# Squares of a head computed five heads ahead instead of four, in front of a wait on ScalarE

**Trace summary.** One profiled execution on the slowest core, in us unless ns is written; L12 is line 12 of the kernel. 1 busy time (PEld: TensorE's weight loads), 2 busy tenths in 40 slices (PEclk: granted clock), 3 DMA queues, 4 the chain that ended last, 5 costly groups with the idle time before them and its releaser, 6 DMA issues.

```text
span 591.4 us, 11446 instructions
## 1 busy us (share of the span) xinstructions
PE 537.9 (91%) x3836; PEld 413.4 (70%) x3867; DVE 439.6 (74%) x1014; ACT 311.8 (53%) x948; POOL 255.6 (43%) x343
## 2 busy tenths in 40 slices
PE   0899899969999979789999998899999999999996
PEld 0677678638989955457677877678777888875554
DVE  4799997797565427699689899998678764457764
ACT  2711212512556545347779755677765775435542
POOL 3867882176656606523147536684444331000000
PEclk9999998898999999889999999999999999999999
DMA  7993001633877754501011000010000000000011
GB/s 217 358 310 90 33 22 45 168 108 100 229 237 225 197 140 125 167 0 51 1 30 35 10 1 10 28 37 2 1 2 0 2 1 2 1 0 19 28 37 62
DMA packets 41776, 46.27 MB, mean 78 GB/s; under 512 B 13038, under 2 KB 34872, under 8 KB 41720
## 3 DMA queue, kind: packets, MB, share of 16 engines
q1 hardware_dynamic: 37512, 34.66, 18.8%
q0 software_dynamic: 3792, 10.36, 7.2%
q10 hardware_dynamic: 416, 0.53, 0.4%
HBM read 33.06 MB, written 12.48 MB: 77 GB/s over the span
## 4 chain that ended last, share of the span: by engine, by line
PE 68%; DVE 19%; ACT 6%; issue 4%; DMA 4%; DVEq 0%; ACTq 0%
PE PS L955 7%; PE PS L838 7%; PE PS L694 6%; PE PS L1036 5%; PE PS L926 4%; PE PS L935 4%; PE PS L892 3%; PE PS L890 3%; PE PS L946 3%; PE PS L846 3%; PE PS L1050 3%; PE PS L909 3%; PE PS L713 2%; DVE WE L1549 2%; ACT WE L616 2%
## 5 line engine op out<-in xcount | busy, mean ns | idle before, releaser
L616 ACT ACTIVATE WE<-PS,R 128x128 f32<-128x128 f32 x256 | 90.0, 377 | 74.0 <-DVE R L1668 73.8
L1265 POOL TENSOR_TENSOR WE<-WE 64x512 f32<-64x512 f32 x22 | 37.0, 1680 | 77.0 <-PE PS L926 55.8
L694 PE MATMUL PS<-AR 128*128 128x336 f32 (+1 forms) x192 | 51.4, 419 | 18.9 <-DMA AR<-Z 14.3
L1229 POOL DMA_INDIRECT XN<-Xn,tok x47 | 45.2, 962 | 31.8 <-PE PS L822 26.2
L694 PEld LDWEIGHTS PS<-AR 128*128 128x128 f32 x192 | 36.3, 196 | 30.4 <-issue 21.0
L616 ACT ACTIVATION_READ_ACCUMULATOR WE<-PS,R 128x1 f32 x256 | 55.1, 215 | 0.0
L1180 POOL TENSOR_TENSOR AR<-CT 128x224 f32<-128x224 f32 (+6 forms) x105 | 47.3, 489 | 11.4 <-PE PS L694 11.4
L838 PE MATMUL PS<-XN,CW 128*128 128x128 f32 x376 | 50.7, 278 | 1.4 <-issue 0.6
L926 PE MATMUL PS<-AR,WE 128*128 128x128 f32 x352 | 46.4, 275 | 4.3 <-ACT WE L616 2.2
L838 PEld LDWEIGHTS PS<-XN,CW 128*128 128x128 f32 x376 | 45.7, 191 | 3.6 <-DVE CW L1488 1.9
L1668 DVE TENSOR_REDUCE R<-PS 128x4 f32<-128x512 f32 x64 | 41.1, 683 | 9.0 <-PE PS L909 8.3
(11 more groups left out here) (218 smaller groups left out, 1263.2 us busy)
## 6 DMA issues: line engine op xcount, KB each, us to landing
YG<-XN SPq DMA_DIRECT2D x47, 128.0 KB
X<-in_x SPq DMA_DIRECT2D x4, 512.0 KB, 6.6
AR<-Z SPq DMA_DIRECT2D x4, 512.0 KB, 9.6
WE<-in_Wd SPq DMA_DIRECT2D x1, 2048.0 KB, 13.2
Xn<-XN SPq DMA_DIRECT2D x16, 128.0 KB, 1.7
AR<-in_Wo SPq DMA_DIRECT2D x1, 2048.0 KB, 10.4
Xm<-X SPq DMA_DIRECT2D x32, 64.0 KB
X<-Xm SPq DMA_DIRECT2D x8, 256.0 KB
```

The lines of the kernel that those rows point to most:

```text
L616: ins = nc.scalar.activation(P[:, u % 2, i, :], bank(a)[:, b * 128:(b + 1) * 128], ACT.Exp, bias=nm[:, u % 2, i:i + 1], accum_out=rs[:, u ...
L694: ins = mm(dst, T[:, h, (lo - k) * 128:(lo - k + 1) * 128], kv[:, h % 2, k, n0:n0 + n], start=(k == 0), stop=(k == lo))
L1229: pool.indirect_dma_start(out=xg[:, n % 4, :], out_offset=None, in_=Xn, in_offset=bass.IndirectOffsetOnAxis(ap=tok[:, n:n + 1], axis=0)).t ...
```

**Old kernel.**

| what | before |
|---|---|
| median of three runs | 592.71 us |
| the profiled execution, its own time | 593.26 us |
| its span, first to last instruction | 591.4 us |
| TensorE (PE) busy | 537.9 us, 91% |
| VectorE (DVE) busy | 439.6 us, 74% |
| ScalarE (ACT) busy | 311.8 us, 53% |
| GpSimd (POOL) busy | 255.6 us, 43% |
| in 60 to 80 us: PE, DVE, ACT, POOL busy of 20 us | 18.07, 18.84, 4.71, 17.08 |
| granted TensorE clock in 60 to 80 us, in 100 to 120 us | 1.00, 0.84 |

**Computes.**

```python
def _L0_xattn_ref(k, v, q, ssm_kernel, D, head_dim):     # k = v = context, q = layernorm(x)
    B, HD, L = k.shape
    H = HD // head_dim                                   # 16 heads of 8 rows, L = 256
    ...
    kv = jnp.einsum('bhil,bhjl->bijhl', k_, v_)
    kv_f = jnp.fft.rfft(kv, n=fft_size)
    kernel_f = jnp.fft.rfft(ssm_kernel, n=fft_size)
    y = jnp.fft.irfft(kv_f * kernel_f, n=fft_size)[..., :L]
    out = y + kv * D[None, None, None, :, None]
    out = jnp.einsum('bijhl,bhil->bjhl', out, q_)
    ...
x = x + jnp.tanh(g_xattn[0]) * _L0_xattn_ref(ctx_2048, ctx_2048, _layernorm(x, axis=-1), ...)
x = x + jnp.tanh(g_ffn[0]) * _L0_ffn_ref(_layernorm(x, axis=-1), ...)
```

**Patch.** In ScalarE's loop over the tiles, the squares of head t + 5 instead of head t + 4 are made at the top of turn t; those of head 4 are made in turn 0 too. The wait inside `squares` (the convolution of two heads before) goes with them.

```diff
             for t in range(NT):
-                if t + 4 < NT:
-                    squares(t + 4)
+                if t == 0:
+                    squares(4)
+                if t + 5 < NT:
+                    squares(t + 5)
                 if t < NT - 2:
                     act.wait_ge(s.rstd2, t + 1)
                     normalise(t, s.xn2)
```

**Outcome.** Run time went down by 0.69%.

The changed kernel took 588.60 us (median of 20 runs, 585.02 to 594.10) against 592.66 us before (20 runs, 588.99 to 597.29). The ratio is 0.9931 with a 95% interval of 0.9910 to 0.9951: 4.1 us less, between 2.9 and 5.3 (592.66 times one minus the ratio).

A forecast was written before the change was run, and what follows sets the result against it. The prediction took VectorE's 9.06 us a pair to bound the heads: of 4.5 us of gaps at most 3.4 come back, 2.8 after allowing for GpSimd. 592.7 - 2.8 = 589.9 us, between 587.2 and 592.5.

The forecast's parts named there:

- What the gap was: Ahead of every second convolution: TensorE's 0.96 us waits for that head's squares, held behind ScalarE's 6.41 us wait for GpSimd's shift.
- Why it repeated: In the loop of heads: the gap stands ahead of every second convolution, five times in the chain, 4.5 us together.
- What limits afterwards: In the heads: VectorE, at 4.53 us a head or 9.06 a pair, lets at most 3.4 us come back.
- GpSimd as the next limit: In the heads: GpSimd, with 1.06 us idle a pair, may limit next and keep a part, leaving 2.8 us.
- The total: Whole kernel: 2.8 us less, from 592.7 to 589.9 us.
- The way to the other side: Routing stage behind the heads: lower clock comes earlier, over a 3 us convolution that would take 6; about 593 us.

**Why the prediction was right.**

**What the gap was: right.** The prediction took the 0.96 us of "issue" ahead of every second convolution for TensorE waiting for the squares of that head, which stood behind ScalarE's wait for the second norm's roots. That wait is the main cause of the gain: without it the stretch of the heads took 58.90 us instead of 62.25. It is shown from three sides. With the squares of the odd heads alone taken ahead, the kernel took 589.3 us against 592.9, and the stretch from head 2 to head 15 took 58.97 us instead of 62.25. With those of the even heads alone taken ahead it took 593.3 us, and the stretch 62.26. With the odd squares put some 0.5 us later, behind one normalisation more, the gap grew from 0.96 to 1.45 us and the kernel took 597.4 us. A fourth run agrees on the gap alone: with ScalarE's order left and GpSimd's roots put ahead of its products, the gap was gone too, but VectorE's sums, now beside those products, lost 0.58 us a pair, and the kernel took 593.3 us.

**Why it repeated: only in part in the prediction.** It named the loop of engines and the wait, but not that the wait closes a ring of two heads' length. The gap returned in every pair of heads because the wait was part of a ring: odd convolution, GpSimd's products, then its roots, ScalarE's normalisations and squares, next odd convolution. In the run with later squares these pieces join end to end, 10.29 us a turn; before the change a turn took 9.81. A ring has no slack, so all that is put into it or taken out of it shows in the time, until another engine is slower.

**What limits afterwards: right.** The prediction set VectorE's 4.53 us a head, read where the gaps had not begun, as the floor, and so 3.4 us as the most that could come back of the 4.5 us of gaps. After the change VectorE runs without idle time at 9.06 us a pair. From head 2 to head 15 that is 13 heads of 4.53 us, 58.9 us, just what the stretch took; it became 3.35 us shorter.

**GpSimd as the next limit: wrong, a term mis-sized.** The prediction took off 0.6 us, from 3.4 to 2.8, because GpSimd had only 1.06 us of idle time in a pair and might keep a part. It kept nothing: its idle time rose to 1.31 us in the shorter pair. The products of the even heads became 2.95 us long instead of 3.59, and the roots' first operation 0.22 instead of 0.68. In the changed order VectorE's sums fall mostly after those products or beside other operations of the roots; beside the sums GpSimd's product of 64 columns had taken 0.79 us, and 0.34 without them. So GpSimd's busy time before was not a fixed amount of work: it held time lost to VectorE.

**The total: 4.1 us (2.9 to 5.3) against 2.8.** The forecast lies just below that interval; the 3.4 us without the part taken off for GpSimd lie in it. The stretch shows 3.35 us; the 0.7 beyond is not resolved by these runs and has no cause that a trace shows. From head 15 to the end the profiled kernels took 492.1 to 496.2 us whatever the edit, and the two ends of this range are two kernels of the same speed, the one before and that with the even squares moved.

**The way to the other side: did not occur.** It was that the routing stage would get its lower clock earlier, over a convolution. The granted clock did fall earlier (0.74 instead of 0.96 over 96 to 100 us, with the heads 0.84 us earlier there), but behind the last convolution. From VectorE's first product of head 15 to the 32 VectorE operations that place the tokens for the experts, at the end of the routing, the time was the same within 0.05 us, 120.45 - 94.37 = 26.08 us after the change and 26.03 before.

**What to carry to other kernels.**

A gap that the chain calls issue, ahead of an instruction that waits for several engines, is worth holding against the ends of all its producers: here one ended 0.1 us before the gap did. Where an engine executes in program order, look for work whose inputs are long there standing behind a wait that depends, round several engines, on that work's own consumer; move it ahead of the wait, and take the floor from a stretch of the same trace in which the wait does not bite. Moving the wait's producer instead can break the ring too, but it also moves that producer's other work, which here met VectorE's sums: the gap was gone, and the kernel took 593.3 us against 592.9.

**What the runs showed of the hardware.**

The same work began at different paces. Up to VectorE's first product of head 2 the order of the work is the same before and after, and yet that product came at 32.96 us before and at 35.47 after. Of this 2.51 us, 0.84 was there before 28 us: the first convolution, from 14.3 us on, took 4.85 us before and 5.68 after, with a granted clock of 1.00 in the profile of both, and what lengthened it is not shown. The rest, some 1.7 us, is TensorE's clock in the profiled execution (windows of TensorE: stretch, its length, busy time, granted clock, DMA share, GB/s; first before, then after):

```profile
28.00:32.00 4.00, 3.28 (x19) 1.00 1.05 290
...
28.00:32.00 4.00, 3.07 (x15) 0.71 1.03 290
```

A token sum that takes 1.28 us in the trace of before, at a granted clock of 1.00, took 2.26 us after, part of the stretch being at the lower of the two levels, 1.2 instead of 2.4 GHz; the convolution behind it lost the other 0.7 us. Over these 4 us the clock was also 1.00 with the odd squares alone ahead. It was 0.65 with the even squares alone ahead, 0.57 with the odd squares later, and 0.64 with the roots first. It follows no edit, and TensorE's busy time in the 4 us ahead does not tell the executions apart: it was 2.53 us before, where the clock stayed, and 2.39 with the odd squares later, where it fell. Together the two make up to 2.5 us of a difference between two single spans, most of what the change is worth, so the stretch between two points of the trace said more than the spans did.
